# Taps ahead of the last moments, a norm's factor on GpSimd, and copies ahead of the rounding

## The edit

- Of the third norm's factor, VectorE keeps the step that makes variance plus epsilon, now in one of two buffers; the eleven steps behind it are gone. GpSimd raises it to the power -0.5 (an exponent of -0.5 is set once by a memset) ahead of its scaling.
- The lists of the FFN change their order. VectorE does the outer taps of chunk 1 before the moments of quad 2, those of chunks 2, 3 and 4 before the moments of quad 3, and these moments after the scale of sequence 0; the magnitudes of quad 3 go from sequence 0 to sequence 2.
- GpSimd does the third norm of quad 3 after its output scale of sequence 0, and the rounding of quad 3 after that of sequence 2.
- ScalarE copies sequence k-1 (turned_back) before it rounds sequence k; its copies of the turned quads move accordingly.
- TensorE's hidden products, and its turns of quads 2 and 3, move in its list.

```diff
@@ gpsimd
+            gp.memset(nwt[:, 3], -0.5).then_inc(s["memset_done"], 1)
...
             def third_norm(g):

                 gp.wait_ge(s["ln3_rstd"], g + 1)
+                gp.wait_ge(s["memset_done"], 3)
+                gp.tensor_tensor(rstd[:, 2, QUAD * g:QUAD * g + QUAD], nwt[:, g % 2], nwt[:, 3], ALU.pow).then_inc(s["ln3_pow"], 1)
+                gp.wait_ge(s["ln3_pow"], g + 1)
                 due(gp, s["xr_ready"], QUAD * (g - 1))
...
             third_norm(2)
             quantised(2)
-            third_norm(3)
-            quantised(3)
             for n in range(B):
                 output_scale(n)
+                if n == 0:
+                    third_norm(3)
+                if n == 2:
+                    quantised(3)
@@ scalar
+            conv_middle(2)
+            conv_middle(3)
             xdT_copy(1)
-            for k in range(-HC, B + 1):
-                if k == 0:
-                    xdT_copy(2)
-                if k == 4:
+            silu(0)
+            silu(1)
+            conv_middle(4)
+            silu(2)
+            conv_middle(5)
+            silu(3)
+            for k in range(B + 1):
+                if k == 5:
                     xdT_copy(3)
                 if k + 6 < B:
                     conv_middle(k + 6)
+                if k >= 1:
+                    turned_back(k - 1)
+                if k == 1:
+                    xdT_copy(2)
                 if 0 <= k < B:
                     rounded(k)
                 if k + 4 < B:
                     silu(k + 4)
-                if k >= 1:
-                    turned_back(k - 1)
@@ vector, third_moments
-                var, y, t = nwt[:, 0], nwt[:, 1], nwt[:, 2]
-                link(ve.tensor_scalar(var, mv[:, 2, quad, 1], 1.0 / D, EPS, ALU.mult, ALU.add))
-                link(ve.tensor_scalar(nwi[...], var.bitcast(mybir.dt.int32), 1, None, ALU.logical_shift_right))
-                link(ve.tensor_scalar(y.bitcast(mybir.dt.int32), nwi[...], -1.0, float(0x5F3759DF), ALU.mult, ALU.add))
-                for i in range(3):
-                    link(ve.tensor_tensor(t, y, y, ALU.mult))
-                    link(ve.scalar_tensor_tensor(out=t, in0=t, scalar=-0.5, in1=var, op0=ALU.mult, op1=ALU.mult))
-                    if i < 2:
-                        link(ve.scalar_tensor_tensor(out=y, in0=t, scalar=1.5, in1=y, op0=ALU.add, op1=ALU.mult))
-                ve.scalar_tensor_tensor(out=rstd[:, 2, quad], in0=t, scalar=1.5, in1=y, op0=ALU.add, op1=ALU.mult)\
-                    .then_inc(s["ln3_rstd"], 1)
+                due(ve, s["ln3_pow"], g - 1)
+                ve.tensor_scalar(nwt[:, g % 2], mv[:, 2, quad, 1], 1.0 / D, EPS, ALU.mult, ALU.add).then_inc(s["ln3_rstd"], 1)
@@ vector, the FFN's list
             conv_sides(0)
             second_sum(2)
+            conv_sides(1)
             third_moments(2)
             group_factor(NQ - 1)
-            for k in range(-HC, B + 2):
-                if k == -3:
-                    magnitudes(2)
-                if k == -2:
-                    second_sum(3)
-                    third_moments(3)
-                if k == 0:
+            conv_sides(2)
+            conv_sides(3)
+            second_sum(3)
+            magnitudes(2)
+            conv_sides(4)
+            for k in range(B + 2):
+                if k == 2:
                     magnitudes(3)
                 if 0 <= k < B:
                     hidden_scale(k)
+                if k == 0:
+                    third_moments(3)
                 if k + 5 < B:
                     conv_sides(k + 5)
@@ tensor
-                    pe.wait_ge(s["xo_ready"], 2)
+                    pe.wait_ge(s["xo_ready"], 3)
...
-                if n == 2:
+                if n == 3:
                     pe.wait_ge(s["xdT_ready"], 4)
...
             quantised_turn(1)
-            for k in range(-HC, B + 2):
-                if k == -2:
-                    gated_product(NQ - 1)
-                if 0 <= k < B:
+            hidden(3)
+            gated_product(NQ - 1)
+            hidden(4)
+            hidden(5)
+            hidden(6)
+            for k in range(B + 2):
+                if k < B:
                     hidden_to_tokens(k)
-                if k == 0:
+                if k == 5:
+                    quantised_turn(3)
+                if 1 <= k <= B:
+                    rounded_back(k - 1)
+                if k == 1:
                     quantised_turn(2)
-                if k == 4:
-                    quantised_turn(3)
+                if k >= 2:
+                    ffn_out(k - 2)
                 if k + 7 < B:
                     hidden(k + 7)
-                if 1 <= k <= B:
-                    rounded_back(k - 1)
-                if k >= 2:
-                    ffn_out(k - 2)
```

More of the change, by code:

```diff
@@ L93, in bass_decoder_block @@
         nwt = sb("nwt", [128, 4, QUAD])
-        nwi = sb("nwi", [128, QUAD], mybir.dt.int32)
         rstd = sb("rstd", [128, 3, B])
@@ L192, in bass_decoder_block @@
             gvar_psum hT_psum h_psum h_scale h_small hc1_ready hc2_ready hc_ready hdq_ready hm_ready
-            hqT_psum hqT_ready hro_ready hsl_ready kq_ready kv_psum lam_ready ln3_rstd ln_mv
+            hqT_psum hqT_ready hro_ready hsl_ready kq_ready kv_psum lam_ready ln3_pow ln3_rstd ln_mv
             ln_stats ln_std mb_ready mb_t memset_done nmr_ready o_kept o_psum outer_ready part_ready
```

## The program it belongs to

```python
x = x + _L0_attn_ref(_layernorm(x, axis=-1), ...)                 # a state-space scan with 4 heads
x = x + _L0_xattn_ref(_layernorm(x, axis=-1), ctx_1024, ...)      # retention over the context, 16 heads of 8
x = x + _L0_ffn_ref(_layernorm(x, axis=-1), w1, conv_w, conv_b, w2)

def _layernorm(x, axis=-1, eps=1e-05):
    m = jnp.mean(x, axis=axis, keepdims=True)
    v = jnp.var(x, axis=axis, keepdims=True)
    return (x - m) / jnp.sqrt(v + eps)

def act_quant(x):
    scale = 127.0 / jnp.clip(jnp.max(jnp.abs(x), axis=-1, keepdims=True), 1e-05)
    return jnp.clip(jnp.round(x * scale), -128, 127) / scale
# bit_linear(x, w): x rounded by act_quant, w rounded to three values, then the product
h = bit_linear(x, w1)                              # 128 -> 512
h = depthwise_conv1d(h.transpose(0, 2, 1), conv_w, conv_b)   # 3 taps along the tokens
h = h.transpose(0, 2, 1)
h = jax.nn.silu(h)
return bit_linear(h, w2)                           # 512 -> 128
```

## Baseline

| | us |
|---|---|
| median of three runs | 316.24 (315.88 to 316.39) |
| the profiled execution's own time | 312.89 |
| its span | 311.0 |
| VectorE busy | 244.8 (79%) |
| TensorE busy | 239.0 (77%) |
| ScalarE busy | 164.9 (53%) |
| GpSimd busy | 145.7 (47%) |

### One profiled run, no edit

One profiled execution on the slowest core, in us unless ns is written; L12 is line 12 of the kernel. 1 busy time (PEld: TensorE's weight loads), 2 busy tenths in 40 slices (PEclk: granted clock), 3 DMA queues, 4 the chain that ended last, 5 costly groups with the idle time before them and its releaser, 6 DMA issues. The chain is left out here.

```text
span 311.0 us, 4441 instructions
## 1 busy us (share of the span) xinstructions
PE 239.0 (77%) x1222; PEld 151.7 (49%) x1230; DVE 244.8 (79%) x633; ACT 164.9 (53%) x393; POOL 145.7 (47%) x221
## 2 busy tenths in 40 slices
PE   0794259999989999999759999888777854877463
PEld 0441244444846848758634575555534431544352
DVE  4688999996885685775637797999997888899953
ACT  1497457962352444534533254427117871899854
POOL 0239017769960000000019999969979385610110
PEclk9999576999999999999959999999899975899967
DMA  7660100000000000000001000000000000000101
GB/s 195 143 197 0 34 2 0 1 2 2 0 0 2 0 0 3 0 0 3 0 2 34 13 22 11 17 8 1 2 1 0 1 0 0 2 17 24 30 20 48
DMA packets 10862, 6.50 MB, mean 21 GB/s; under 512 B 2236, under 2 KB 10198, under 8 KB 10840
## 3 DMA queue, kind: packets, MB, share of 16 engines
q1 hardware_dynamic: 10840, 6.24, 7.4%
HBM read 5.19 MB, written 1.05 MB: 20 GB/s over the span
## 5 line engine op out<-in xcount | busy, mean ns | idle before, releaser
L359 POOL TENSOR_TENSOR zv<-zv 128x512 f32<-128x512 f32 x32 | 39.9, 1268 | 1.3
L341 POOL TENSOR_TENSOR x<-x,o_b 128x512 f32<-128x512 f32 x4 | 6.0, 1494 | 68.8 <-ACT xn L561 68.8
L1264 PE MATMUL bank<-zv,upper 128*128 128x512 f32 x64 | 32.2, 612 | 1.9 <-POOL zv L359 1.9
L1325 PE MATMUL bank<-vc,w 128*128 128x512 f32 x32 | 19.6, 699 | 12.1 <-DVE rotT L1022 12.1
L1185 PE MATMUL bank<-featT,hb_row 65*128 65x512 f32 x64 | 28.1, 592 | 0.0
L889 DVE TENSOR_TENSOR kq<-bank,rotT 128x512 f32<-128x512 f32 x32 | 22.0, 690 | 4.3 <-PE bank L1185 4.2
L953 DVE TENSOR_TENSOR zv<-bank,zv 128x512 f32<-128x512 f32 x32 | 20.9, 681 | 5.5 <-PE bank L1264 5.4
L899 DVE TENSOR_TENSOR wgt<-bank,dec 128x512 f32<-128x512 f32 x16 | 11.0, 690 | 15.4 <-PE bank L1204 13.3
L1273 PEld LDWEIGHTS bank<-ident,zv 128*128 128x128 f32 x128 | 17.3, 200 | 11.2 <-DVE zv L959 6.9
L581 ACT ACTIVATE zv<-bank 128x128 f32<-128x128 f32 x16 | 4.4, 275 | 34.3 <-DVE zv L943 17.9
L539 ACT ACTIVATE junk<-zv 128x256 f32<-128x256 f32 x16 | 6.7, 418 | 26.6 <-DVE zv L907 26.6
(11 more groups left out here) (239 smaller groups left out, 679.0 us busy)
## 6 DMA issues: line engine op xcount, KB each, us to landing
x<-in_x_dram SPq DMA_DIRECT2D x4, 256.0 KB, 4.3
hbs_row<-in_ctxT_dram SPq DMA_DIRECT2D x16, 64.0 KB, 2.0
out_dram<-xo SPq DMA_DIRECT2D x8, 128.0 KB, 1.8
w<-in_w_dram SPq DMA_DIRECT2D x2, 256.0 KB, 3.2
hb_row<-in_hb_row_dram SPq DMA_DIRECT2D x1, 260.0 KB
hbs_row<-in_hbs_row_dram SPq DMA_DIRECT2D x1, 260.0 KB
w_big<-in_w_big_dram SPq DMA_DIRECT2D x1, 256.0 KB, 3.1
w_q<-in_w_q_dram SPq DMA_DIRECT2D x1, 256.0 KB, 3.0
```

The costliest lines, as they stand in the source:

```text
L359: gp.tensor_tensor(outer[:, n % 2, half_, :].rearrange("p r (h e) -> p r h e", e=XE), keys[:, half_].unsqueeze(3).broadcast_to([128, XE // ...
L1264: pe.matmul(bank[4 + 2 * (n % 2) + i][:, :], upper[:, :], half_.rearrange("p r d -> p (r d)"), start=True, stop=True).then_inc(s["csum_psu ...
L1325: pe.matmul(bank[2 + m % 3][:, :], w1[:, c * 128:c * 128 + 128], xdT[:, QUAD * g:QUAD * g + QUAD, :].rearrange("p b s -> p (b s)"), start= ...
```

## A guess before measuring

From 200 us on the kernel was taken as bound mostly by VectorE. The terms 4.3 + 2.1 + 0.5 - 0.4 gave 6.5 us off, so 309.7 us, between 305.5 and 314.0.

## Timing with the edit

Faster: a run takes 1.6% less time than it did.

The changed kernel takes 310.50 us (median of four runs, 308.94 to 310.85) against 316.06 us for the kernel before (313.88 to 316.39). The ratio is 0.984, with a 95% interval of 0.9801 to 0.9878: 5.1 us faster by the ratio, between 3.9 and 6.3 (5.6 by the medians). Medians in this document are over all executions, while the ratios leave out five slow ones, more than 1.5% above the fastest of their kernel: four of the 36 of the kernel before (317.88 to 319.11 us) and one of the kernel with the power for quad 3 alone (317.31 us).

A forecast was written before the change was run, and what follows sets the result against it.

The forecast's parts named there:

- the steps of quads 2 and 3: Third norm, quads 2 and 3: all eleven VectorE steps per quad come off where VectorE is longest, 4.3 us gained.
- those of quads 0 and 1: Third norm, quads 0 and 1: half counted, since GpSimd is busy too and now raises to the power, 2.1 us gained.
- the taps ahead: Taps of chunks 2 and 3 before the last quad's moments: token loop starts sooner, at most 0.5 us gained.
- the copies ahead: Token loop: copy before the next rounding makes the last four tokens wait for TensorE's turn, net loss 0.4 us.
- The strongest rival: Power on GpSimd takes some 4 us a quad, delaying outer products or last norms; near 320 us; slower chance 0.09.

## Review

### Why the gain was near the forecast while its terms were not

The forecast was 309.7 us, and 310.5 us was measured. The sum held; most of its terms did not. It had 4.3 us for the steps of quads 2 and 3, 2.1 for those of quads 0 and 1, 0.5 for the taps ahead, less 0.4 for the copies ahead, 6.5 us in all; the traces show about 2.3, 0, 0.7 and, not cleared of the clock, 0.5, which makes 3.5. (A quad is a group of four of the 16 sequences; its statistics are VectorE's first step behind the sum that ends the second layer; the scale of a sequence is VectorE's maximum over its hidden values; the taps are VectorE's part of the convolution, chunk by chunk.)

**The main cause.** The time comes off between quad 2's statistics and the scale of sequence 12: 50.74 us in the trace, where the kernel before took 53.73. Of these 2.99 us the larger part is VectorE's Newton steps leaving the last quads: with GpSimd's power alone and every list in its old order the same work took 51.41 us (2.32 off), with the new lists alone, Newton steps kept, 53.05 (0.68 off). Which quad the power's part comes from depends on the order. In the old order most belongs to the last quad: with the power there alone the work took 52.02 us (1.71 off), though on the whole time this share is not clear of noise (ratio 0.9966, 0.9928 to 1.0003). In the new order the larger part comes off in quad 2: from its statistics to quad 3's it took 10.33 us with the Newton steps and 8.97 with the power (1.36 off), and from there to the scale of sequence 12 42.72 and 41.77 us (0.95 off). In the whole time the power and the lists both count, and their order is less sure: the power alone gave a ratio of 0.9911 (0.9877 to 0.9945), the new lists alone 0.9961 (0.9922 to 0.9999), both together 0.984, while the medians of the two single ones, 312.73 and 312.48 us, do not part them.

**That all of the steps of quads 2 and 3 come off, 4.3 us: this step failed.** It took a busy VectorE for a binding one, from stretches (200 to 220 and 270 to 285 us) that do not hold these steps. In the stretch with quad 2's steps ScalarE was the fuller, 7.63 of 8 us against VectorE's 6.56 (kernel before, columns PE, PEld, DVE, ACT, POOL):

```profile
246.00:254.00 8.00, 4.39 (x18) 2.37 (x17) 6.56 (x25) 7.63 (x10) 3.72 (x5) 0.95 0.00 0
```

The steps of quad 2 ended in the kernel before at 248.94 us, and the next work on VectorE needs a factor of the second layer's group norm that ScalarE finished at 248.75: two lists of the same length. First ScalarE's list, where two loads of a function table stand in front of the two functions, then VectorE's last step and that next work:

```profile
244.34 1.28 ACT L594 ACT_TABLE_LOAD   x1
246.12 0.69 ACT L594 ACTIVATE zv<-bank,eps 128x512 f32<-128x512 f32 x1 [0.50 <-PE bank L1286]
246.83 1.28 ACT L600 ACT_TABLE_LOAD   x1
248.12 0.63 ACT L600 ACTIVATE kq<-zv 128x512 f32<-128x512 f32 x1
...
248.78 0.16 DVE L1004 SCALAR_TENSOR_TENSOR rstd<-nwt 128x4 f32<-128x4 f32 x1
248.86 0.69 DVE L965 TENSOR_TENSOR zv<-zv,kq 128x512 f32<-128x512 f32 x1
```

With the steps gone and nothing else moved, VectorE stood still for 2.02 us in their place. The profile before showed no idle time there, because the wait was covered exactly. In the changed kernel the taps of chunk 1 fill most of that place and VectorE waits only 0.71 us for the factor; there the missing steps bring the work behind it 1.38 us forward, still not 2.1. For quad 3 the forecast left out that the norm itself moves by less than the steps: the power's 1.04 us stands in their place ahead of GpSimd's 3.1 us of scaling, and with the power alone VectorE then waited 1.52 us for it instead of 0.40. So 2.3 us came off that work instead of 4.3, in either order.

**That half of the steps of quads 0 and 1 come off, 2.1 us: this step failed altogether.** With the Newton steps put back for these two quads alone, the changed kernel took 309.77 us, no longer than the 310.50 without them. By the traces GpSimd's outer products hold that stretch. GpSimd's own waits for these two factors fell from 4.48 us to 0.77, but the two powers took 2.08 us and the two scalings behind them 0.78 more. So its last outer product ended only 0.82 us sooner after GpSimd's bias of quad 2 (36.90 us against 37.72), and VectorE's freed time went into waits: 4.5 us for TensorE's running sums and 2.1 us for GpSimd between 200 and 240 us, where it had waited 1.4 us in all before. In the profiled execution TensorE gave even that back. It waited 2.36 us for the last outer product, and its next products ran slowly (TensorE in the changed kernel):

```profile
236.81 3.18 PE L1271 MATMUL bank<-zv,upper 128*128 128x512 f32 x4 [2.36 <-POOL zv L359]
239.78 1.82 PE L1280 MATMUL bank<-ident,zv 128*128 128x128 f32 x8
```

In the kernel before the same two groups took 1.99 and 1.05 us:

```profile
237.70 1.99 PE L1264 MATMUL bank<-zv,upper 128*128 128x512 f32 x4
239.53 1.05 PE L1273 MATMUL bank<-ident,zv 128*128 128x128 f32 x8
```

The granted clock was 0.63 from 236.8 to 241.3 us, partly at the lower level of 1.2 GHz, against 1.00 for this work before; from the last outer product to quad 2's statistics it took 7.99 us instead of 6.37. With the copies alone put back behind the rounding, and so with the same lists up to there, the clock had fallen 6.6 us earlier, was back at 1.00, and the same way took 6.36 us. The Trainium skill ("TensorE: Matmul & The Clock Gate", Part 1) says that the throttled level is the default and that activity releases it; the traces agree in part, as the fall comes behind the engine's wait of 2.3 us in three kernels, while in the kernel before none came behind a wait of 2.93 us that ended at 234.39.

**That the taps ahead are worth 0.5 us at most: near.** The new lists took 0.68 us off the work from quad 2's statistics to the scale of sequence 12, but the path to it was not the forecast's. The first scale came 6.2 us sooner in the trace (258.58 against 264.81 us), and at sequence 2 the lead was down to 3.4 us, since the last quad's moments, magnitudes and a wait of 0.89 us for GpSimd now lie inside the loop. By sequence 12 it was 2.0 us. The forecast named that wait. It did not see that the loop itself would be longer: from sequence 2 to 12 the kernel before took 28.59 us and the changed one 29.94, and all five kernels with the taps ahead lie between 29.9 and 30.4, all three with the old order of the taps between 28.6 and 28.8. Putting TensorE's and ScalarE's old lists back in the loop left it at 30.08 us, so those are not the cause. What remains is the later place of the last quad's norm, of TensorE's turns of quads 2 and 3 and of ScalarE's copies of them; which of these it is was not tried, and the cause stays open. One visible piece follows the magnitudes' wait for GpSimd: TensorE idles 2.14 us, its next hidden product takes 2.02 us instead of 1.08, and the turn behind it is late by 0.54 us.

**That the copies ahead cost 0.4 us: not borne out, and in the two traces the sign was the other.** The mechanism is there: in the last four sequences the copies wait 0.70, 0.49, 0.49 and 0.49 us for TensorE's turns. But the last turn no longer waits behind a copy (it began 0.72 us after its rounding ended, and now 0.06), and between the two traces the net is a gain: from the scale of sequence 12 to the last sum 9.31 us against 9.83. The three kernels profiled with the copies ahead took 9.2 to 9.3 us there, the five with the copies behind 9.8 to 11.0, though in four of these five TensorE's granted clock was also lower from 300 to 308 us (0.50 to 0.71, against 0.84 to 0.93 in the others). With the copies alone put back behind, the whole kernel took 310.42 us, the same as with them ahead, so on the total this gain is not shown.

**The power's price.** The strongest rival had it at some 4 us a quad, a price that came from no row, and the time near 320 us. Four were measured at 1.03 to 1.05 us.

**What stays open.** The traces of the two kernels explain 2.5 us, while the ratio of the runs says 5.1 and their medians 5.6. The kernel before runs from 312.8 to 316.4 us, and its profiled execution was ahead of the profiled executions of all seven other kernels already at 200.8 us, GpSimd's bias of quad 2 (they reach that point at 200.97 to 202.13 us), in a part that the change hardly touches. Its mean granted clock does not follow its time (316.43 us at 0.919, 313.11 us at 0.906). So the terms of the forecast are judged by single executions, and the 2.6 us by which the ratio goes beyond the traces have no cause shown. That the sum came out near the measured time is therefore luck for the most part: its two largest terms gave 6.4 us where the traces show 2.3, and what no trace explains filled much of that gap.

### What to carry to other kernels

An engine without a gap is not yet the engine that binds: before counting removed work as gained, look up when the input of the very next instruction became ready, because a removed step can turn, us for us, into a wait that its own busy time had covered. Such a wait is the place for other work: here taps moved into it, and the missing steps of quad 2 then brought the next work forward by 1.38 us instead of 0.07. When work moves to another engine, its new duration stands on the path of whatever waits for the result, and the freed time brought nothing measurable where that other engine was already the limit. Starting a loop earlier by leaving work for inside it gave back most of the lead here (6.2 us at the first scale, 2.0 at sequence 12), so compare at the loop's late iterations and not at its first.

### What was not expected of the hardware

- GpSimd's power on a 128x4 tile takes 1.03 to 1.05 us, about half of eleven dependent VectorE steps on the same tile (2.1 us at 0.16 to 0.17 us each).
- The logarithm and the exponential of one group factor each had a table load of 1.28 us in front. The length agrees with the Trainium skill ("ScalarE: Activation LUTs", What ACT_TABLE_LOAD costs). Its section on table sets has a set that holds both functions, with which the second load would fall away; no run here shows that.
